# The products of probabilities and token rows, taken over four heads at a time

## The edit

`U` is now done once for two pairs, with the probabilities of four heads side by side, and writes to four banks instead of two for each pair: two for the late queries (eight blocks of keys, 512 columns in the first four and then 512, 384, 256 and 128) and two for the early ones (four blocks, of 512, 384, 256 and 128 columns). The turned probabilities lie in one set, `probs`, held once: `p_hi` of the next two pairs waits for the `U` that reads it. `V` of both pairs comes after all four `U`, and takes its columns from `mixed`, which now has four heads. The chunks in which the probabilities are turned are cut anew. All numbers that sort the common order are new, with a row for each pair in place of one row for pairs 3 to 6. The bias `b2` of the experts is loaded after the last scores, to make room.

The diff, with the tables of the order cut to two rows of each side:

```diff
...
-PAIR_START = 959.21
-PAIR_PERIOD = 26.98
+PAIR_START = 85.0
+PAIR_PERIOD = 25.0
 PAIR_AT = {
...
-    "U": [[28.63, 38.75], [28.05, 37.15], [28.51, 36.79], [28.51, 36.78], [37.95, 37.99]],
-    "V": [[44.62, 44.7], [52.44, 52.48], [48.63, 48.67], [49.37, 49.41], [47.22, 47.26]],
...
+    "U": [[], [16.98, 16.99, 31.85, 34.29], [], [33.99, 34, 36.84, 38.02], [], [24.07, 24.64, 24.66, 27.76], [], [17.28, 17.29, 19.66, 19.67]],
+    "V": [[60.53, 61.49], [46.49, 46.88], [81.29, 81.3], [56.65, 56.68], [65.58, 73.66], [51.26, 52.47], [44.68, 49.19], [25.13, 25.14]],
...
+def row(u):
+    return u
 
 
 def common_order():
@@ -174,7 +178,7 @@
 
             count = PAIRS + 2 if table is SPLIT_AT else PAIRS
             placed += [(at + PAIR_START + PAIR_PERIOD * u, op, k, u)
-                       for u in range(count) for k, at in enumerate(pairs[u if u < 3 else 3 if u < 7 else u - 3])]
+                       for u in range(count) for k, at in enumerate(pairs[row(u)])]
     return [step for _, *step in sorted(placed, key=lambda s: s[0])]
 
 
@@ -183,6 +187,7 @@
 CONV_TURNS = [step for step in ORDER if step[0] in ("turn", "z_turn", "own_rows", "own_turn")]
 RING = 3
 RING_OPS = [step for step in ORDER if step[0] in ("proj", "U") or step[:2] == ("V", 0)]
+QUAD = 4
 
 
 class Weights:
@@ -260,11 +265,10 @@
         self.lnp = sb("ln2", [P, 2, DC])
         self.wg = sb("w_gate", [P, DC, EXPERTS])
         self.b1 = sb("b1", [P, EXPERTS, IC])
-        self.b2 = sb("b2", [EXPERTS, D])
         self.earlier = sb("earlier", [P, EXPERTS, EXPERTS])
         self.tables = ((self.mask, t["mask"]), (self.rope, t["rope"]), (self.rope_own, t["rope_own"]), (self.bias, t["bias"]))
         self.expert_constants = ((self.lnp, t["ln2"]), (self.wg, t["w_gate"].rearrange("(c p) e -> p c e", p=P)),
-                                 (self.b1, t["b1"]), (self.b2, t["b2"]), (self.earlier, t["earlier"]))
+                                 (self.b1, t["b1"]), (self.earlier, t["earlier"]))
         self.ident_loaded, self.tables_loaded, self.expert_loaded = sem("ident_loaded"), sem("tables_loaded"), sem("expert_loaded")
 
 
@@ -715,9 +719,8 @@
 
     prob = [[sb(f"prob_{n}{j}", [P, w]) for n, w in (("long", SEQ), ("short", HALF))] for j in range(2)]
 
-    both = [[sb(f"both_{part}{i}", [P, KB // 2, 2, ROWS], F32R) for part in "hl"] for i in range(2)]
-    late = [[sb(f"late_{part}{i}", [P, KB // 2, 2, P], F32R) for part in "hl"] for i in range(2)]
-    mixed = [sb(f"mixed_{part}", [P, DC, 2 * ROWS], F32R) for part in "hl"]
+    probs = [sb(f"probs_{part}", [P, 3 * TG, QUAD, P], F32R) for part in "hl"]
+    mixed = [sb(f"mixed_{part}", [P, DC, 2, QUAD, P], F32R) for part in "hl"]
     value = [sb(f"value_{part}", [P, 2, ROWS], F32R) for part in "hl"]
     nmax, rsum, rinv = sb("nmax", [P, 4]), sb("rsum", [P, 4]), sb("rinv", [P, 4])
 
@@ -735,7 +738,7 @@
     u_done, u_hi, u_lo = sem("u_done"), sem("u_hi"), sem("u_lo")
     v_done, o_hi, o_lo, w_done = sem("v_done"), sem("o_hi"), sem("o_lo"), sem("w_done")
 
-    sh.w_done = w_done
+    sh.w_done, sh.s_done = w_done, s_done
 
     def ring(op, k, p):
         return ps_ring[:, RING_OPS.index((op, k, p)) % RING, :]
@@ -752,7 +755,7 @@
             if before == "proj":
                 eng.wait_ge(r_lo, 6 * of + i + 1)
             elif before == "U":
-                eng.wait_ge(u_lo, 2 * of + i + 1)
+                eng.wait_ge(u_lo, 2 * (of - 1) + i + 1)
             else:
                 eng.wait_ge(o_lo, 2 * of + 2)
 
@@ -768,19 +771,22 @@
 
 
     seen = 2 * OWN
+    CHUNKS = (((0, 2), (0, 3), (0, 4), (0, 5)), ((1, 0), (1, 1), (0, 0), (0, 1)), ((1, 2), (1, 3), (0, 6), (0, 7)))
 
     def turned_probs(part, p, j, c):
+        head = 2 * (p % 2) + j
+        blocks = probs[part][:].rearrange("p (a b) h q -> p a b h q", b=TG)
         if c == 0:
-            return late[p % 2][part][:, :, j, :]
+            return probs[part][:, TG + 2:TG + 6, head, :]
         if c == 1:
-            return both[p % 2][part][:, 0:2, j, :]
-        return both[p % 2][part][:, 2:4, j, seen:ROWS]
+            return blocks[:, 0:2, 0:2, head, :]
+        return blocks[:, 0:3:2, 2:4, head, seen:P]
 
     def turned_psum(c):
         if c == 0:
             return ps_t[:].rearrange("p (b q) -> p b q", q=P)
-        blocks = ps_t[:].rearrange("p (b q) -> p b q", q=ROWS)
-        return blocks if c == 1 else blocks[:, :, seen:ROWS]
+        blocks = ps_t[:].rearrange("p (a b q) -> p a b q", a=2, b=2)
+        return blocks if c == 1 else blocks[:, :, :, seen:P]
 
     def sync(sp):
 
@@ -854,12 +860,16 @@
 
                 j, c = k // 3, k % 3
                 act.wait_ge(t_done, 6 * p + k + 1)
-                wait(act, u_done, 2 * (p - 1))
+                wait(act, u_done, QUAD * (p // 2) - (2 if c == 0 else 0))
                 nc.scalar.activation(turned_probs(0, p, j, c), turned_psum(c), ACT.Copy).then_inc(p_hi, 1)
             elif op == "u_hi":
-                act.wait_ge(u_done, 2 * p + k + 1)
-                wait(act, v_done, 2 * p)
-                nc.scalar.activation(mixed[0][:, k, :], ring("U", k, p), ACT.Copy).then_inc(u_hi, 1)
+                if p == 1:
+
+                    act.wait_ge(sh.based, RT)
+                act.wait_ge(u_done, 2 * (p - 1) + k + 1)
+                wait(act, v_done, 2 * (p - 1))
+                nc.scalar.activation(mixed[0][:, k % 2, 1 - k // 2].rearrange("p h q -> p (h q)"), ring("U", k, p),
+                                     ACT.Copy).then_inc(u_hi, 1)
             elif op == "o_hi":
 
                 act.wait_ge(v_done, 2 * p + 2)
@@ -907,8 +917,9 @@
                 nc.vector.tensor_tensor(turned_probs(1, p, j, c), turned_psum(c), turned_probs(0, p, j, c),
                                         ALU.subtract).then_inc(p_lo, 1)
             elif op == "u_lo":
-                dve.wait_ge(u_hi, 2 * p + k + 1)
-                nc.vector.tensor_tensor(mixed[1][:, k, :], ring("U", k, p), mixed[0][:, k, :], ALU.subtract).then_inc(u_lo, 1)
+                dve.wait_ge(u_hi, 2 * (p - 1) + k + 1)
+                hi, lo = (m[:, k % 2, 1 - k // 2].rearrange("p h q -> p (h q)") for m in mixed)
+                nc.vector.tensor_tensor(lo, ring("U", k, p), hi, ALU.subtract).then_inc(u_lo, 1)
             elif op == "o_lo":
                 dve.wait_ge(o_hi, 2 * p + 2)
                 head = 2 * p + k
@@ -965,9 +976,7 @@
                 pe.wait_ge(long_normed, 2 * p + j + 1)
                 if c:
                     pe.wait_ge(short_normed, 2 * p + j + 1)
-                blocks = range(KB // 2, KB) if c == 0 else range(2 * c - 2, 2 * c)
-                parts = [(0, b) for b in blocks] if c == 0 else [(short, b) for b in blocks for short in (1, 0)]
-                for at, (short, b) in enumerate(parts):
+                for at, (short, b) in enumerate(CHUNKS[c]):
                     ins = nc.tensor.transpose(ps_t[:, at * P:(at + 1) * P], prob[j][short][:, b * P:(b + 1) * P],
                                               sh.ident[:])
                 ins.then_inc(t_done, 1)
@@ -976,26 +985,27 @@
 
                 ring_free(pe, op, k, p)
                 heat(nc, sh, (op, k, p), ring(op, k, p)[:, 0:P])
-                if p == 0:
+                if p == 1:
                     pe.wait_ge(sh.tok_lo, 2 * HALVES)
                 pe.wait_ge(p_lo, 6 * p + 6)
-                out = ring(op, k, p).rearrange("p (j q) -> p j q", j=2)
-                for b in range(KB):
-                    first = b * OWN
+                out = ring(op, k, p).rearrange("p (h q) -> p h q", h=QUAD)
+                late, c = k < 2, k % 2
+                for b in range(KB if late else KB // 2):
+                    first = OWN * (max(0, b - KB // 2) if late else b)
                     for n, (x, y) in enumerate(WHOLE):
-                        probs = both[p % 2][y][:, b, :, first:ROWS] if b < KB // 2 else late[p % 2][y][:, b - KB // 2, :, first - P:P]
-                        ins = nc.tensor.matmul(out[:, :, first:ROWS], sh.tok[x][:, b, k * P:(k + 1) * P], probs,
-                                               start=(b + n == 0), stop=(b == KB - 1 and n == 2))
+                        ins = nc.tensor.matmul(out[:, :, first:P], sh.tok[x][:, b, c * P:(c + 1) * P],
+                                               probs[y][:, (TG if late else 0) + b, :, first:P],
+                                               start=(b + n == 0), stop=(b == (KB if late else KB // 2) - 1 and n == 2))
                 ins.then_inc(u_done, 1)
             elif op == "V":
-                pe.wait_ge(u_lo, 2 * p + 2)
+                pe.wait_ge(u_lo, QUAD * (p // 2 + 1))
                 pe.wait_ge(weights.vo_lo, 2 * p + k + 1)
                 if k == 0:
                     ring_free(pe, op, k, p)
                 rows = slice(k * ROWS, (k + 1) * ROWS)
                 for n, (a, b) in enumerate(WHOLE):
                     for c in range(DC):
```

(94 more changed lines are left out.)

47 lines of the change are left out of this document (3 added, 44 removed), and 8 rows, old and new, of the table CONV_AT.

## What the kernel has to compute

```python
h = layernorm(x, ln1_w, ln1_b)                       # 1024 x 256 per sequence
q, k = rope(h @ wq + bq), rope(h @ wk + bk)          # 16 heads of 128
probs = softmax(causal(q @ k.T / sqrt(128)))
out = (probs @ (h @ wv + bv)) @ wo + bo              # the kernel takes (probs @ h) @ wv
y = x + out
y = y + moe(layernorm(y, ln2_w, ln2_b))              # top 2 of 4 experts
```

## Baseline

| | |
|---|---|
| time, median of 3 runs | 308.79 us (308.74 to 309.01) |
| time of the profiled execution | 308.79 us |
| its span on the slowest core | 307.0 us (all cores 303.8 to 307.0) |
| TensorE busy (PE) | 280.7 us, 91% of the span |
| VectorE busy (DVE) | 227.2 us, 74% |
| ScalarE busy (ACT) | 197.3 us, 64% |
| GpSimd busy (POOL) | 193.7 us, 63% |
| chain of work that ended last | PE 66%, DVE 15%, ACT 11% |

### Profiler output for the unedited kernel

How to read it: one execution, slowest core, us unless ns; L and a number is a source line. 1 busy time by engine, 2 the same in 40 slices (tenths; PEclk the granted TensorE clock), 3 DMA queues, 4 the chain that set the end, 5 groups by cost and what they waited for, 6 DMA issues and landing times.

```text
span 307.0 us, 4710 instructions; the slowest of 8 cores (303.8 to 307.0 us)
## 1 busy us (share of the span) xinstructions
PE 280.7 (91%) x1688; PEld 242.5 (79%) x1688; DVE 227.2 (74%) x481; ACT 197.3 (64%) x374; POOL 193.7 (63%) x204
## 2 busy tenths in 40 slices
PE   8997898877786999999999999999999989888996
PEld 7865697865564788889898888888988979777995
DVE  2796497586899889777978887887888885422685
ACT  1466738527788779668777787787878774421160
POOL 1055978723787768568649748939746786875321
PEclk9997999789799999999999999999999999999999
DMA  6980000010040102001200400300020204012001
GB/s 152 308 286 10 0 2 1 0 68 3 0 137 1 61 9 68 2 0 67 73 0 1 139 0 2 137 0 3 26 114 0 69 0 138 1 70 68 2 0 34
DMA packets 7390, 15.77 MB, mean 51 GB/s; under 512 B 1860, under 2 KB 3912, under 8 KB 7240
## 3 DMA queue, kind: packets, MB, share of 16 engines
q1 hardware_dynamic: 7368, 15.48, 15.6%
HBM read 15.22 MB, written 0.26 MB: 50 GB/s over the span
## 4 chain that ended last, share of the span: by engine, by line
PE 66%; DVE 15%; ACT 11%; issue 3%; POOL 3%; DVEq 0%; ACTq 0%; POOLq 0%
PE b_ps_ring L987 18%; PE b_ps_ring L936 15%; PE b_ps_t L971 6%; PE b_ps_long L957 5%; ACT b_swp L837 5%; DVE a_ps_in L540 4%; PE a_ps_out L596 3%; PE b_ps_ring L998 3%; PE b_ps_w L1006 3%; PE b_ps_short L957 3%; PE a_ps_in L661 3%; PE a_ps_out L675 2%; POOL b_swp L803 2%; DVE b_ps_ring L889 2%; DVE b_ps_ring L882 1%
## 5 line engine op out<-in xcount | busy, mean ns | idle before, releaser
L837 ACT ACTIVATE b_swp<-b_ps_ring,bias 64x512 f32<-64x512 f32 (+1 forms) x96 | 58.8, 612 | 12.4 <-PE b_ps_ring L936 10.5
L803 POOL TENSOR_TENSOR b_swp<-b_swp,rope 128x512 f32<-128x512 f32 x32 | 41.3, 1291 | 35.0 <-ACT b_swp L837 34.3
L882 DVE SCALAR_TENSOR_TENSOR b_ps_ring<-b_ps_ring,bias,rope 128x512 f32<-128x512 f32 x32 | 24.1, 754 | 10.6 <-ACT b_swp L837 10.4
L889 DVE TENSOR_TENSOR b_ps_ring<-b_ps_ring,b_swp 128x512 f32<-128x512 f32 (+1 forms) x48 | 29.2, 608 | 2.4 <-POOL b_swp L803 1.3
L971 PE MATMUL b_ps_t<-ident,b_prob_long 128*128 128x128 f32 x128 | 25.8, 276 | 1.9 <-DVE b_both_l L907 1.3
L224 POOL TENSOR_TENSOR qk_l<-raw_qk,qk_h 128x512 fp32r<-128x512 f32 x20 | 26.3, 1314 | 0.5
L233 POOL TENSOR_TENSOR vo_l<-raw_vo,vo_h 128x512 fp32r<-128x512 f32 x20 | 25.6, 1286 | 0.4
L936 PE MATMUL b_ps_ring<-h_h,qk_h 128*128 128x512 f32 x64 | 22.9, 439 | 3.2 <-DVE b_k_l L893 2.1
L858 ACT ACTIVATE b_both_h<-b_ps_t 128x512 fp32r<-128x512 f32 (+1 forms) x32 | 17.4, 544 | 12.6 <-PE b_ps_t L971 12.4
L845 ACT ACTIVATE b_k_h<-b_ps_ring 128x512 fp32r<-128x512 f32 x32 | 19.1, 599 | 9.4 <-DVE b_ps_ring L889 9.3
L987 PE MATMUL b_ps_ring<-b_both_h,tok_h 128*128 128x512 f32 (+1 forms) x64 | 23.5, 367 | 1.7 <-DVE b_both_l L907 1.7
(11 more groups left out here) (238 smaller groups left out, 867.2 us busy)
## 6 DMA issues: line engine op xcount, KB each, us to landing
raw_qk<-w_qk_dram SPq DMA_DIRECT2D x10, 512.0 KB, 3.3
raw_vo<-w_vo_dram SPq DMA_DIRECT2D x10, 512.0 KB, 3.3
a_x<-x_dram SPq DMA_DIRECT2D x4, 256.0 KB, 6.3
a_wi<-w_in_t_dram SPq DMA_DIRECT2D x4, 256.0 KB, 6.3
rope<-rope_dram SPq DMA_DIRECT2D x1, 1024.0 KB, 10.6
a_wo<-w_out_t_dram SPq DMA_DIRECT2D x1, 512.0 KB, 8.2
mask<-mask_dram SPq DMA_DIRECT2D x1, 512.0 KB, 10.3
rope_own<-rope_own_dram SPq DMA_DIRECT2D x1, 256.0 KB, 10.9
```

Source lines behind the costliest of these rows:

```text
L803: nc.gpsimd.tensor_tensor(swp[:, k % 2, 0:n], swp[:, k % 2, 0:n], table(1, r), ALU.mult).then_inc(sin_done, 1)
L837: ins = nc.scalar.activation(swp[to, k % 2, 0:n], ring("proj", k, p)[of, 0:n], ACT.Identity, bias=sh.bias[of, int(r < 2), head:head + 1])
L882: nc.vector.scalar_tensor_tensor(out=ps, in0=ps, scalar=sh.bias[:, int(r < 2), head:head + 1], in1=table(0, r), op0=ALU.add, op1=ALU.mult) ...
L889: nc.vector.tensor_tensor(ps, ps, swp[:, k % 2, 0:n], ALU.add).then_inc(added, 1)
```

## A guess before measuring

The prediction took TensorE to bound the kernel in the middle of the attention. From 308.8 us it took 4.2 saved on U and added 1.4 lost at both ends, giving 306.0 us, range 302.5 to 311.0 us.

## Timing with the edit

Run time went up by 5.0%.

The kernel after takes 324.04 us (median of 3 runs, 324.01 to 324.37), 15.2 us more than the 308.79 us of before; the ratio is 1.0495, with a 95% interval of 1.0471 to 1.0519.

What follows compares the result with a forecast made beforehand.

Steps and rivals of the forecast that it cites:

- TensorE bounds the kernel in the middle: Middle of the attention: TensorE busy 26.89 of 27 us, so time taken from it there comes off the end.
- The price of the products: U on TensorE: a late U 4.70 us, an early one 1.90; 13.20 against 14.24 us per two pairs, 4.2 saved in all.
- 1.4 us lost at both ends: Attention's start and end: 1.4 us given back; later projections fill most of the gap, other engines bring last probabilities earlier.
- the sum: Whole kernel: 308.8 us less 4.2 saved on U plus 1.4 lost at both ends gives 306.0 us.
- The strongest way to the other side: Both ends: 3.8 us more idle and 6.1 us more behind the last probabilities, giving 314.5 us; slower overall had 0.29.
- the first gap: Before the second pair's probabilities are turned: no U can run, TensorE already lacks work; a repeat adds 3.8 us idle.

## Looking back

### Why the prediction was wrong

The main cause: done for four heads at a time, the products of probabilities and token rows (U) wait for the second pair, and at the end of the attention U and V of the pair before the last come behind the last probabilities, while nothing takes the room that they leave. On core 5, which ran at the same clock (0.989) in both kernels, the work from the last turning of probabilities (T) to the end of the attention grew from 15.2 to 23.9 us: 8.7 of the 10.7 us that the change costs there. With U and V of that one pair moved in the kernel before (a second place for what U leaves, and the bias loaded late, to make it possible) the time rose from 308.7 to 320.0 us, and the same stretch grew to 23.7 us on a core at 0.984, where 1.1 us of it are a lower clock.

- **TensorE bounds the kernel in the middle, so that time taken from it is taken from the end.** True of the kernel before, where TensorE was idle 0.5 us from 134 to 242 us (4 x 27 less the busy time, core 5). After the change it is idle 3.9 us in the same stretch; for 2.0 us of them T waits for the split of the chunk ahead of it. A bound that was read from the kernel before did not outlast the change.
- **The price of the products.** Right. A late U was put at 4.70 us and takes 4.69 us; the four U at the end were put at 13.20 us and take 13.5 us (269.60 to 284.55 less the wait of 1.41). The smaller number of narrow products is a gain: with products by pairs put back into the new order the kernel took 333.1 us, 9.1 us more, of which only some 4.2 are the products' own length. But a saving of TensorE's time was not a saving of the kernel's, as the next steps show. The Trainium skill, TensorE: Matmul & The Clock Gate, "Back-to-back issue gap", says that the spacing of products in a stream is set by the load of the stationary operand as well as by the product. The trace agrees in so far as three products of 128 columns take 0.28 us and three of 256 0.36 us, far from half; that the load is the reason, no run here shows.
- **1.4 us lost at both ends, since other engines have slack to bring the last probabilities earlier.** This is the step that failed. VectorE, with 22.56 us busy in 27, and ScalarE, with 20.81, had slack in throughput, but the last probabilities are paced by a chain, in which each step waits for the one before: score, maximum, exponential, normalising, T, and the split of one chunk before the next can be turned (its last chunks start 2.07 us apart in the kernel after). In place of the 1.4 us stand, on core 5, 8.7 us at the end, by which the work behind the last T grew, and at the start 6.0 us more of idle TensorE (10.8 us from 80 to 134 us, against 4.8); the last T starts 2.0 us later and not earlier. In the run that moved one pair, the first T of the last pair waited 3.88 us for the normalising step on GpSimd, which kept its place in the chain: 0.68 us earlier than before, the head start that this run had already.
- **What the sum left out.** It named the longer U at the end (13.2 in place of 7.1 us) and let the 1.4 us cover it. V of the pair ahead of the last it counted nowhere. Measured, the longer U are 6.2 us (13.5 against 7.3), those V 1.5 us, and the wait for the last U to be split 1.41 us; shorter waits elsewhere bring the 9.2 us to 8.7.
- **The strongest way to the other side**, in which the first gap comes again and the last probabilities come no earlier, had the right mechanism but too small a size: it put the end 5.7 us later, where core 5 ended 10.7 us later. It also had no term for the clock. Between the slowest cores of the two kernels lie 15.3 us, and 4.6 of them are there because the slowest core of after ran at 0.952 on average and needed 322.3 us, 7.2 more than core 5, while that of before ran at 0.978 and needed 307.0 us, 2.6 more than core 5.

What is not settled: why the last T starts 2.0 us later on core 5, although 8.8 us of U and V no longer stand before it. The idle time of TensorE from 80 to 134 us (6.0 us more) and from 134 to 242 us (3.4 us more) pushes it back, and the shorter products pull it forward; no run takes these apart. Nor is it settled how much of the tail a new order could fill, and how much of the cost is a poor order. Laid out anew by one rule, products by pairs took 332.8 us, by pairs that wait for the second pair 339.3 us, and in fours 351.6 us. So waiting cost 6.5 us there, and the single set of probabilities with the wide products 12.3 us, each together with whatever the rule made of its layout, as the same rule lost 24 us against the order of before with the products of before. In the order of the kernel after, products by pairs with a double set were no faster (333.1 us), but that order was made for the single set.

### What to carry to other kernels

Price the start and the end of a pipeline apart from its middle: when work is gathered into larger groups, ask what stands behind the last input of the last group, and count all steps that hang on it, not only the one that is gathered. Before work is moved out of a stretch, look at what follows it there: if the next instruction waits for a chain on other engines, the work was filling a wait, and its room stays empty. The Trainium skill, Perfetto Trace Analysis, "Optimization Strategy", says that a kernel whose most contended engine changes over time may gain from interleaving these stretches; the kernel before did that with U and the chain of T, and the run that took the U and V of one pair out of it lost 11.3 us.

### What the runs showed of the hardware

The same program ran at different clocks on cores of one chip: in the kernel after core 5 had 0.989 and ended at 315.1 us, core 2 had 0.952 and ended at 322.3 us. From 80 to 107 us TensorE was busy 21.08 us on core 2 at a clock of 0.82, and did 88 products there; on core 5 it did 99 at 1.00, busy 19.68 us. Taking U out of a stretch lowered the clock as well. Windows of core 6 from 242 to 269 us, in the kernel before:

```profile
242.00:269.00 27.00, 23.41 (x157) 20.82 (x156) 15.64 (x32) 14.67 (x30) 18.73 (x21) 1.00 0.18 66
```

and with U and V of the pair before the last put behind the last T:

```profile
242.00:269.00 27.00, 16.72 (x91) 13.76 (x91) 13.84 (x28) 12.14 (x25) 18.42 (x20) 0.89 0.18 59
```

There the clock fell to the lower of its two levels (1.2 GHz in place of 2.4) behind the wait of 3.88 us, and products of 512 columns started 0.43 us apart in place of 0.23, so that six products of scores took 2.70 us in place of 1.48, and later the first U 4.75 us in place of 3.64. So idle time of TensorE was paid for twice. The Trainium skill, TensorE: Matmul & The Clock Gate, "What's actually happening", says that the throttled state is the default and that activity releases it; these two rows agree in direction, 1.00 at 23.41 us of work and 0.89 at 16.72. The busy time of a row does not tell it alone, as the slower products of a low clock fill it: 21.08 us at 0.82 on core 2, 19.68 us at 1.00 on core 5.
